# Gather and scatter of a two-layer expert mixture: the GpSimd program written out, its indices read from the token table

## What was changed

The POOL program of both layers' mixtures is written out step by step, with no loop. `indices`, the copy that fills it and its semaphore are gone; each gather and each addition names its column of `token` directly. The waits stand where they are needed: a gather waits only for the transposes of tile i-4, whose buffer it takes (before: tile i-3), and an addition waits for its result and for tile i-2 only after the step's gather has been issued. Step s still issues the gather of tile s and then the addition of tile s-7. Nothing changes on the other engines.

```diff
@@ -55,8 +55,6 @@
-PICKS_BEFORE = [0, SLOTS_T[0] + LAG]
-POOL_STEADY = 11
@@ -142,7 +140,6 @@
-        indices = sb("indices", [P, 4, 2], U32)
@@ -297,7 +294,6 @@
-        token_picked = sem("token_picked")
@@ -589,70 +585,31 @@
-                def pick(ii, off):
...
-                    nc.gpsimd.tensor_copy(dst, src).then_inc(token_picked, 1)
...
-                def gather(off):
-                    r = off % 4
+                def gather(i):
+
+                    if i >= 4:
+                        pool.wait_ge(xT_ps[l], i - 3)
                     nc.gpsimd.indirect_dma_start(
-                        out=xt[:, r, :], out_offset=None, in_=xs[l][:, :],
-                        in_offset=bass.IndirectOffsetOnAxis(ap=indices[:, r, 1:2], axis=0)).then_inc(xt_loaded[r], 16)
-
-                def add_rows(off):
-                    r = off % 4
-                    place_r = (off + LAG) % 4
+                        out=xt[:, i % 4, :], out_offset=None, in_=xs[l][:, :],
+                        in_offset=bass.IndirectOffsetOnAxis(ap=token[:, i:i + 1], axis=0)).then_inc(xt_loaded[i % 4], 16)
+
+                def add_rows(i):
+
+                    pool.wait_ge(y_sb[l], i + 1)
+                    if i >= 2:
+                        pool.wait_ge(y_summed[(i - 2) % 4], TILES_BEFORE[l][(i - 2) % 4] + 16 * ((i - 2) // 4) + 16)
                     nc.gpsimd.indirect_dma_start(
-                        out=acc[l][off % 2][:, :],
-                        out_offset=bass.IndirectOffsetOnAxis(ap=indices[:, place_r, 0:1], axis=0),
-                        in_=yt[:, r, :], in_offset=None, compute_op=ALU.add).then_inc(y_summed[r], 16)
-
-                def pool_step(ii, off):
...
-                pick(0, 0)
-                for s in range(POOL_STEADY):
-                    pool_step(0, s)
-                with pool.Fori(0, (SLOTS_T[l] - POOL_STEADY) // UNROLL) as ii:
-                    for q in range(UNROLL):
-                        pool_step(ii, POOL_STEADY + q)
-                for s in range(SLOTS_T[l], SLOTS_T[l] + LAG):
-                    pool_step(0, s)
+                        out=acc[l][i % 2][:, :], out_offset=bass.IndirectOffsetOnAxis(ap=token[:, i:i + 1], axis=0),
+                        in_=yt[:, i % 4, :], in_offset=None, compute_op=ALU.add).then_inc(y_summed[i % 4], 16)
...
+                for s in range(SLOTS_T[l] + LAG):
+                    if s < SLOTS_T[l]:
+                        gather(s)
+                    if s >= LAG:
+                        add_rows(s - LAG)
```

More of the change, by code:

```diff
@@ L605, in takes_part @@
-                def takes_part(ii, off):
-                    known, n = isinstance(ii, int), SLOTS_T[l]
-                    return not known or off < n, not known or 0 <= off - LAG < n
-                def gather(off):
-                    r = off % 4
-                    nc.gpsimd.indirect_dma_start(
-                        out=xt[:, r, :], out_offset=None, in_=xs[l][:, :],
-                        in_offset=bass.IndirectOffsetOnAxis(ap=indices[:, r, 1:2], axis=0)).then_inc(xt_loaded[r], 16)
```

## The computation

```python
# layer 0: 8 experts, 2 for each token          (layer 1: 16 experts, 4 for each token)
scores = xf @ gate_w.T + gate_b + bias
top_scores, top_idx = jax.lax.top_k(scores, TOP_K)
gates = jax.nn.softmax(top_scores, axis=-1)
comb = jnp.sum(jax.nn.one_hot(top_idx, E) * gates[..., None], axis=1)
h = jax.nn.silu(jnp.einsum('td,ehd->teh', xf, w1) + b1)
y = jnp.einsum('teh,edh->ted', h, w2) + b2
out = jnp.einsum('ted,te->td', y, comb)          # x = x + gb * out
```

## The kernel as it stood

| | |
|---|---|
| runs | 691.23, 691.54, 694.9 us (median 691.54) |
| span of the profiled execution | 693.0 us |
| PE busy | 531.5 us (77%) |
| DVE busy | 371.5 us (54%) |
| ACT busy | 245.4 us (35%) |
| POOL busy | 269.0 us (39%) |
| POOL: additions (L619) | x70, 113.2 us busy |
| POOL: gathers (L612) | x70, 70.3 us busy |
| POOL: copies of indices (L603) | x84, 43.4 us busy |

### Profiler output for the unedited kernel

The page is one execution under the profiler, slowest core; times in us unless marked ns, Lnnn a source line. Parts: engine busy times, 40 slices in busy tenths (PEclk is TensorE's granted clock), DMA queues, the critical chain, the costliest instruction groups (busy, mean ns, idle before and its releaser), DMA issues.

```text
span 693.0 us, 10488 instructions
## 1 busy us (share of the span) xinstructions
PE 531.5 (77%) x3140; PEld 343.4 (50%) x3141; DVE 371.5 (54%) x854; ACT 245.4 (35%) x542; POOL 269.0 (39%) x285
## 2 busy tenths in 40 slices
PE   4679977987649777637897879863679999999960
PEld 3344544545547665315454445543636666666630
DVE  4855756545663222288386636566934444544424
ACT  1225534554132222003264335521424444444420
POOL 2300103001026888430001150046048888888852
PEclk9898989899658999959799989995679999999995
DMA  7097466634103545707828272173013444444445
GB/s 269 2 131 145 122 100 110 127 106 178 61 16 67 83 80 70 156 2 96 99 81 136 62 124 94 50 318 111 0 54 70 77 79 73 79 79 83 71 52 180
DMA packets 44499, 67.41 MB, mean 97 GB/s; under 512 B 6417, under 2 KB 37857, under 8 KB 44209
## 3 DMA queue, kind: packets, MB, share of 16 engines
q1 hardware_dynamic: 29872, 45.45, 27.4%
q0 software_dynamic: 14592, 21.51, 19.4%
HBM read 36.83 MB, written 17.30 MB: 78 GB/s over the span
## 4 chain that ended last, share of the span: by engine, by line
PE 51%; DMA 15%; DVE 13%; ACT 6%; POOL 5%; issue 5%; SPq 4%; POOLq 0%; DVEq 0%; ACTq 0%
PE bank L1552 13%; PE bank L1573 6%; DMA big<-parts 5%; DMA sums<-ptm,indices 5%; PE bank L1399 5%; PE bank L1442 4%; PE bank L1418 4%; ACT ptm L757 3%; SPq L409 3%; PE bank L1372 3%; DVE mx L1022 3%; PE bank L1520 3%; DMA big<-mT 2%; PE bank L1534 2%; POOL ptm L612 2%
## 5 line engine op out<-in xcount | busy, mean ns | idle before, releaser
L1022 DVE TENSOR_REDUCE mx<-bank 128x4 f32<-128x512 f32 (+2 forms) x96 | 99.2, 1042 | 76.1 <-PE bank L1402 75.4
L619 POOL DMA_INDIRECT sums<-ptm,indices x70 | 113.2, 1617 | 22.9 <-issue 21.2
L1552 PE MATMUL bank<-big,ptm 128*128 x280 | 111.7, 522 | 0.0
L757 ACT ACTIVATE ptm<-bank 128x512 f32<-128x512 f32 x160 | 90.3, 596 | 53.3 <-PE bank L1421 51.0
L1418 PE MATMUL bank<-big 98*128 98x128 bf16 (+3 forms) x256 | 68.8, 326 | 22.8 <-DMA big<-mT 14.2
L1399 PE MATMUL bank<-big 96*128 96x128 bf16 (+3 forms) x256 | 67.3, 329 | 15.8 <-DMA big<-parts 11.6
L409 POOL DMA_DIRECT2D big<-parts x24 | 13.0, 553 | 166.1 <-PE bank L1421 166.1
L612 POOL DMA_INDIRECT ptm<-token_rows,indices x70 | 70.3, 1004 | 17.0 <-issue 12.9
L1573 PE MATMUL bank<-big,ptm 128*128 (+1 forms) x280 | 72.1, 379 | 0.0
L603 POOL COPY indices<-token 128x2 uint32 (+2 forms) x84 | 43.4, 516 | 57.1 <-DVE token L1174 42.6
L1214 DVE TENSOR_SCALAR tok<-bank 128x256 f32<-128x256 f32 x47 | 19.9, 424 | 84.9 <-PE bank L1552 84.9
(11 more groups left out here) (174 smaller groups left out, 872.3 us busy)
## 6 DMA issues: line engine op xcount, KB each, us to landing
big<-parts SPq DMA_DIRECT2D x72, 128.0 KB, 7.7
big<-in_moe_dram SPq DMA_DIRECT2D x8, 768.0 KB, 4.3
big<-in_moe_dram SPq DMA_DIRECT2D x1, 6144.0 KB, 19.6
sums<-zeros SPq DMA_DIRECT2D x4, 1152.0 KB, 6.4
ptm<-sums SPq DMA_DIRECT2D x16, 256.0 KB, 4.6
big<-in_moe_dram SPq DMA_DIRECT2D x8, 432.0 KB, 4.0
big<-parts POOLq DMA_DIRECT2D x24, 128.0 KB, 5.1
wqkv<-in_wqkv_dram SPq DMA_DIRECT2D x2, 768.0 KB, 6.8
```

The costliest lines, as they stand in the source:

```text
L619: nc.gpsimd.indirect_dma_start(out=acc[l][off % 2][:, :], out_offset=bass.IndirectOffsetOnAxis(ap=indices[:, place_r, 0:1], axis=0), in_=y ...
L757: nc.scalar.activation(dst, src, ACT.Exp).then_inc(b_exp[l], 1)
L1022: nc.vector.tensor_reduce(mx[:, g % 2, :].rearrange("p (j i) -> p j i", j=HG)[:, j0:j0 + n, i], a_view(c), AX.X, ALU.max).then_inc(a_max[l ...
L1552: last = nc.tensor.matmul(dst, xtT[:, off % 2, k, :], moe_w1(l, k, e), start=False, stop=(k == KD - 1))
```

## Expected

POOL was taken to bound layer 0's tiles and PE layer 1's. Gains of 2.75 us in layer 0 and 0.27 in layer 1 made 3.0, from 691.54 to 688.5 us; range 684.2 to 691.8, own range 687.7 to 689.3.

## Measured

The edit saved 0.58% of the run time.

In eight runs each, taken in turn on one chip, the kernel before took 693.29 us (median; 691.23 to 694.9) and the changed kernel 688.9 us (686.59 to 691.24). The ratio is 0.9942, with a 95% interval of 0.9915 to 0.9969: 4.0 us faster, between 2.1 and 5.9. On another chip the same two gave 0.9925 (0.9897 to 0.9953), 5.2 us. Forecast were 688.5 us and a gain of 3.0.

A forecast was written before the change was run, and what follows sets the result against it.

The forecast's parts named there:

- first addition, with the start: Layer 0, addition of tile 0: 1.60 us earlier, as its wait moves behind the gather of tile 7; includes 0.27 from earlier gathers.
- addition to gather of tile 8: Layer 0, from the addition of tile 0 to the next gather: 1.94 us instead of 2.00, a gain of 0.06.
- fourteen steps: Layer 0's steady part on POOL: steps of 3.21 instead of 3.27 us, a gain of 0.88 us.
- last seven additions: End of layer 0, each held by the landing of tile i-2: 15.49 instead of 15.70 us, a gain of 0.21.
- layer 1: First two gathers gain 0.23 us, the steady state nothing, the last addition 0.04; together 0.27 us.
- The price of a wait: Where a wait really holds POOL: 0.73 us to the DMA's start, the middle of 0.69 and 0.76.
- The start: Layer 0's first two gathers: first at 203.57 instead of 203.78, second at 204.99 instead of 205.26, so PE's tiles start 0.27 earlier.
- B: Waits between gather and addition pass late; layer 0 steps of 3.33 to 3.43 us, 690.2 to 691.6 us; chance 0.23.
- D: POOL's stream cannot run ahead past a wait; 0.73 us between gather and addition, steps about 3.6 us, 697.9 us; chance 0.07.
- C: POOL's DMAs overlap or have shorter gaps; layer 0 steps of 2.93 or 2.64 us, 684.2 or 679.9 us; chance 0.18.
- E: Removed copies were hidden and a code stall eats the moved wait: no change, 691 us; chance 0.04.

The follow-up runs named there:

- e_best: Changed kernel with the token wait first at the start, and landing before result for layer 0's last seven additions and layer 1's last: 686.37 us, ratio 0.9884.
- f3: Changed kernel's order and waits, but indices again copied once a step into a ring of eight places: 691.49 us, ratio 0.9952.
- f2: Changed kernel without copies, but all waits of a step ahead of its gather again, as in the kernel before: 691.51 us, ratio 0.9955.
- f4: Changed kernel, but a gather waits for the transposes of tile i-3 again instead of tile i-4: 690.14 us, ratio 0.9945.
- e_swap: Changed kernel with an addition's two waits in the other order, landing of tile i-2 before result of tile i: 688.41 us, ratio 0.9916.
- f1: Kernel before with only its POOL loop written out, copies, ring and waits unchanged: 692.73 us, ratio 0.9992.

## Review

### Why the prediction was right, and where its sum was off

The forecast had the sign, the places and the rank of the gains right: the first addition and the steps of layer 0 carry it, layer 1's steps nothing. Its sizes, term by term, against the means of the two traces of each kernel:

| term | forecast | measured |
|---|---|---|
| first addition, with the start | 1.60 | 2.10 |
| addition to gather of tile 8 | 0.06 | 0.06 |
| fourteen steps | 0.88 | 1.22 |
| last seven additions | 0.21 | 0.34 |
| layer 1 | 0.27 | 0.81 |
| together | 3.02 | 4.53 |

The remaining 0.02 us of the 4.55 lie between the last gather and its addition.

**The price of a wait was the step that failed.** The forecast took 0.73 us "where a wait really holds POOL" from rows in which the late wait was in each case a further one behind another: the token wait behind two, the result behind the copy's, the landing behind the result's. Nothing in the trace of before showed a late wait carried by the DMA. And the 0.77 us behind the result aren't the price of a wait alone: 0.12 us behind the result a copy starts, and 0.47 us behind the copy the addition. The chain before, in the earlier trace rows:

```profile
666.87 0.18 POOL indices L603
667.05 0.47 issue
```

In the changed kernel the wait for the result is the first one of its addition, with no copy between, and it costs 0.28 us. That is 0.45 us of the first addition and nearly all that is missing in layer 1, where the last results find POOL waiting: 0.78 us became 0.28, and 0.50 us were gained where 0.04 stood in the sum. The rest of layer 1's gain, 0.31 us, is against 0.23 forecast.

**The start.** The first two gathers gained 0.10 and 0.08 us, together 0.18 for 0.27. Here the token wait is still the last of three, so a held wait it remained, but 0.73 us was too little for it. The chain after:

```profile
203.02 0.04 POOLq L607
203.06 0.80 issue
```

From the wait (L607) to the gather at 203.87 it is 0.85 us, and from the end of the table's write 0.88. Why it is more than in front of an addition is open. In e_best, where this wait is the first, it is 202.30 - 202.02 = 0.28 us.

**The first addition** came from the moved wait, as forecast: f3 has it without the removal of the copies, and f2 with the removal but without the move has 1.72 us open. The gather of tile 7 did start in idle time (214.23, forecast "near 214.4"). What the forecast didn't single out is that this needed the looser bound on the buffer: with the old one, 0.96 us of the gain are gone (f4).

**The steps** were the gap of 0.30 us that the forecast chose from the nearest row, 1.31 us from gather to addition. The copy's real cost was 0.087 instead of 0.06 us, because the DMAs themselves are also 0.01 to 0.02 us shorter (0.99 for 1.01, 1.59 for 1.60), which no row of before could show. Fourteen such steps turn 0.03 us into 0.34.

**The last seven additions** are still held by the landing, with the 0.73 us that the forecast took. They gained 0.34 us for 0.21, and the order of the waits, not the removed copy, was what could have been won there: 1.3 us more (e_swap).

**Nothing was given back later.** After layer 0's last addition the first sum with `x` starts 9.64 and 8.86 us later before, 8.91 and 9.45 us after: the gain passes on.

**The rivals.** *B* (waits held behind the DMA) and *D* (0.73 us open between gather and addition) fall with the gap of 0.30 us in which two fulfilled waits stand: a wait that is fulfilled when it is reached costs nothing that the trace shows. *C* (DMAs overlap) falls with the 0.30 us between addition and gather in every kernel without copies. The Trainium skill ("GPSIMD Engine Reference", Instruction dispatch), by which the next instruction starts on a core as soon as its own share is done, doesn't show in these DMAs: 0.99 + 0.30 + 1.59 + 0.30 = 3.18 us leaves no overlap in a step of 3.186. *E* (no change, a stall of code) falls with f1's 0.9992 and with the steps of the changed kernel: from the gather of tile 8 to that of tile 22 no gap is longer than 0.31 us.

What stays open is the scatter outside the two mixtures, 207.2 to 209.8 us in layer 1's attention for code that is the same in all kernels. It makes 2.0 of the 8.4 us by which the first pair of spans differ. In the chains, landings of `big<-parts` of 10 us and more appear on both sides. That the scatter has no part in the difference of the medians isn't shown. Open are also why PE's clock rises sooner in some executions than in others, and why the price in front of the first gather is longer.

### What to carry to other kernels

Write the wait that is expected to be the late one directly as the first wait of an instruction, and the ones long fulfilled behind it; on POOL's DMAs the difference was 0.45 us for an addition and 0.6 us for the first gather, each time POOL really waited. Which wait is late can differ between the start, the steady part and the end of one loop. A removed or moved step is to be priced also by what it makes of the waits that are left: here the wait that mattered stood behind others, with a copy between it and its DMA. In an order written out by hand, waits stand as late and as loose as the buffers allow, since everything behind a wait inherits it (1.8 us for one step in this kernel).

### What the runs showed of the hardware

- From the release of the wait that a POOL DMA carries itself to its start it takes 0.27 to 0.29 us (seven profiles); of a further wait 0.73 to 0.78 us (release at 268.30, start at 269.03; 657.75 and 658.50; in f2 214.75 and 215.50), and 0.88 us in front of the first gather. It is so for waits on PE, ACT, DVE and a landing alike.
- Two indirect DMAs of POOL behind each other keep a gap of 0.30 us whether nothing or two fulfilled waits stand between; behind a copy that runs beside an addition it is 0.16 to 0.17 us, behind one that POOL had waited for 0.47 us.
- Gathers and additions of 128 rows of 256 numbers are 0.02 and 0.01 us shorter without copies beside them (0.99 and 1.59 us).
- A loop of four steps a turn on POOL is as fast as the same steps written out: 45.82 and 45.84 us for fourteen.
